# Attention's v projection as three rounded products over 128 weight columns

## What was changed

The rounded high part and the low rest now cover the v columns of the attention weights too. The parts of h are kept in a buffer of their own, `split_h`, with 64 columns per image (49 and 15 zeros) and two places each for high and low, so that chunks alternate. v takes two images (128 columns) of these parts as the stationary side and, per 128 rows of depth, multiplies high h by high and by low weights and low h by high weights: 12 products of 256 columns per half of v, in place of 8 fp32 ones with 64 stationary columns. q and k read 50 columns per image (400 in place of 392). The load of the LSTM weights waits for the last v in place of the last k; the buffer of parts is cleared and rounded once at the start; and the DMA scratch is made smaller.

```diff
@@ -134,6 +134,7 @@
...
+HALF_H = 2 * BC * TP
...
@@ -166,15 +167,16 @@
 
         alias = {}
         with ExitStack() as views_only:
-            for name, w in (("memory", 4 * N), ("hidden", 2 * N + 16), ("mixed", 2 * N), ("dec_sb", width(DEC_COLS)),
-                            ("lstm_sb", LSTM_COLS), ("enc_sb", width(ENC_COLS))):
+            for name, w in (("memory", 4 * N), ("hidden", 2 * N), ("mixed", 2 * N), ("dec_sb", width(DEC_COLS)),
+                            ("lstm_sb", LSTM_COLS), ("enc_sb", width(ENC_COLS)), ("split_h", 4 * HALF_H)):
                 alias[name] = views_only.enter_context(nc.sbuf_tensor(name + "_rounded", [P, w], F32R))
         memory = sb("memory", [P, 4 * N])
-        hidden = sb("hidden", [P, 2 * N + 16])
+        hidden = sb("hidden", [P, 2 * N])
         mixed = sb("mixed", [P, 2 * N])
         dec_sb = sb("dec_sb", [P, width(DEC_COLS)])
         lstm_sb = sb("lstm_sb", [P, LSTM_COLS])
         enc_sb = sb("enc_sb", [P, width(ENC_COLS)])
+        split_h = sb("split_h", [P, 4 * HALF_H])
         xn = sb("xn", [P, N])
         acc = sb("acc", [P, N])
         routed = sb("routed", [P, N // 4])
@@ -297,7 +299,7 @@
 
         enc_x = ([(mixed[:, x:x + 2 * CH], mixed[:, r:r + CH]) for x, r in
                   ((0, 2 * CH), (N, 3 * CH), (N + 2 * CH, N + 6 * CH), (N + 4 * CH, N + 7 * CH))]
-                 + [slots(lstm_sb, 4 * DF + 4 * CH + s * 3 * CH, 2, 1) for s in S4])
+                 + [slots(lstm_sb, 6 * DF + s * 3 * CH, 2, 1) for s in S4])
         enc_a = [slots(memory, s * N, 2, 2) for s in S4]
 
 
@@ -319,9 +321,11 @@
         (kz1, prob0, prob1, prob2, pt0, pt1, vodd, mx0, mx1, tot0, tot1, ot0, ot1, ot_hi, aow_hi, aow_lo), att_end = carve(
             memory, 0, 4 * CH, NH * TP, NH * TP, NH * TP, NH * T, NH * T, BC * 8 * 32, NH, NH, NH, NH, 2 * CH, 2 * CH,
             2 * CH, 2 * DF, 2 * DF)
-        (w_qk, hid_hi, hid_lo), _ = carve(lstm_sb, 0, 4 * DF, 2 * CH, 2 * CH)
-        w_qk3 = w_qk.rearrange("p (k n) -> p k n", k=2)
-        aiw3 = enc["aiw"].rearrange("p (k n) -> p k n", k=2)[:, :, 0:2 * DF]
+        w_qkv = lstm_sb[:, 0:6 * DF]
+        w_qkv3 = w_qkv.rearrange("p (k n) -> p k n", k=2)
+        aiw3 = enc["aiw"].rearrange("p (k n) -> p k n", k=2)
+        padded = [split_h[:, x * HALF_H:(x + 1) * HALF_H].rearrange("p (k b t) -> p k b t", k=2, b=BC) for x in range(4)]
+        hid_hi, hid_lo = padded[0:2], padded[2:4]
         assert att_end <= 4 * N
         (qs0, qs1, kz0), _ = carve(dec_sb, 0, 2 * CH + 16, 2 * CH + 16, 4 * CH)
         kz = [v.rearrange("p (m b o t) -> p m b o t", m=2, b=BC, o=2) for v in (kz0, kz1)]
@@ -380,7 +384,7 @@
                 sp.wait_ge(proj_kept, e * ALL_KEPT + 1)
                 sp.dma_start(enc_sb[:, :], encw[e]).then_inc(enc_in, 16)
 
-                sp.wait_ge(proj_kept, e * ALL_KEPT + KEPT["k", 1, NCH - 1])
+                sp.wait_ge(proj_kept, e * ALL_KEPT + KEPT["v", 1, NCH - 1])
                 sp.wait_ge(ro.sem, ro.before(1))
 
                 for c in S8:
@@ -560,24 +564,26 @@
                                               lambda k: aow_lo[:, k * DF + m * P:k * DF + (m + 1) * P],
                                               lambda k: tile(ot_hi, k), lambda k: tile(ot[c % 2], k))
                     elif name == "v":
-                        if m == 0:
-                            pe.wait_ge(en[min(c + 1, NCH - 1)].sem, en[min(c + 1, NCH - 1)].before(e, 1))
                         for pl in (0, 1):
+                            o = ps[:, 6 + m, pl * DF:(pl + 1) * DF]
                             for k in (0, 1):
-                                for h in (0, 1):
-                                    b0 = k * N + (BC * c + 2 * (2 * m + pl) + h) * T
-                                    last = mm(ps[64 * h:64 * h + 64, 6 + m, pl * DF:(pl + 1) * DF],
-                                              hidden[:, b0:b0 + TP],
-                                              enc["aiw"][:, k * 3 * DF + 2 * DF:(k + 1) * 3 * DF], k == 0, k == 1)
+                                image = 2 * (2 * m + pl)
+                                hi, lo = (rounded(v[c % 2][:, k, image:image + 2, :].rearrange("p b t -> p (b t)"))
+                                          for v in (hid_hi, hid_lo))
+                                w_hi_, w_lo_ = (rounded(w[:, k, 2 * DF:3 * DF]) for w in (w_qkv3, aiw3))
+                                mm(o, hi, w_hi_, k == 0, False)
+                                mm(o, hi, w_lo_, False, False)
+                                last = mm(o, lo, w_hi_, False, k == 1)
                     else:
                         if (name, m) == ("q", 0):
                             pe.wait_ge(qk_lo, e + 1)
                             pe.wait_ge(hid_rest, e * NCH + (c + 1))
                             held(pe)
                         at = (DF if name == "k" else 0) + m * P
-                        last = three_products(bank(6 + m), lambda k: w_qk3[:, k, at:at + P],
+                        last = three_products(bank(6 + m, BC * (T + 1)), lambda k: w_qkv3[:, k, at:at + P],
                                               lambda k: aiw3[:, k, at:at + P],
-                                              lambda k: tile(hid_hi, k), lambda k: tile(hid_lo, k))
+                                              lambda k: hid_hi[c % 2][:, k, :, 0:T + 1],
+                                              lambda k: hid_lo[c % 2][:, k, :, 0:T + 1])
                     last.then_inc(proj_run, 1)
 
                 half_slots, part_slots = e * (SCORE_SLOTS // 2), e * (SCORE_SLOTS // SETS)
@@ -801,7 +807,9 @@
 
 
             V.memset(avg[:, :], 1.0 / P)
-            V.memset(hidden[:, 2 * N:2 * N + 16], 0.0)
+            V.memset(split_h[:, :], 0.0).then_inc(h_clear, 1)
+            dve.wait_ge(h_clear, 1)
+            V.tensor_copy(rounded(split_h[:, :]), split_h[:, :])
             V.memset(vbd[:, :], 0.0)
             V.memset(routed[:, :], 0.0).then_inc(clear, 4)
             started = [(st.sem, st.start) for st in tk + gr + fi + [ro] + en + pr + su + de]
@@ -1193,10 +1201,10 @@
 
                 def round_hid(c):
 
-                    if c:
-                        act.wait_ge(proj_run, e * len(PROJECTIONS) + (AT["k", 1, c - 1] + 1))
+                    if c > 1:
+                        act.wait_ge(proj_run, e * len(PROJECTIONS) + (AT["v", 1, c - 2] + 1))
                     act.wait_ge(en[c].sem, en[c].before(e, 1))
-                    A(rounded(hid_hi).rearrange("p (k n) -> p k n", k=2), hid2[:, :, chunk(c)],
+                    A(rounded(hid_hi[c % 2][:, :, :, 0:T]), hid2[:, :, chunk(c)].rearrange("p k (b t) -> p k b t", t=T),
                       ACT.Copy).then_inc(hid_rounded, 1)
 
                 act.wait_ge(bias_products, e + 1)
@@ -1214,7 +1222,7 @@
                         act.wait_ge(de[c].sem, de[c].before(e))
                     if i:
                         act.wait_ge(ro.sem, ro.before(1))
-                        A(rounded(w_qk).rearrange("p (k n) -> p k n", k=2), aiw3, ACT.Copy).then_inc(qk_hi, 1)
+                        A(rounded(w_qkv3), aiw3, ACT.Copy).then_inc(qk_hi, 1)
                     for s in S4:
                         evac(en, e, i * STREAMS + s, "w1", enc_a[s][0], enc["b1"], ACT.Relu)
                     for s in S4:
@@ -1234,13 +1242,16 @@
 
                 part_slots = e * (SCORE_SLOTS // SETS)
 
+                def qk_bank(m):
+                    return bank(6 + m, BC * (T + 1)).rearrange("p (b t) -> p b t", b=BC)[:, :, 0:T]
+
                 def keep(name, m, c):
                     act.wait_ge(proj_run, e * len(PROJECTIONS) + (AT[name, m, c] + 1))
                     if name == "q":
-                        last = A(tile(qs[c % 2], m), bank(6 + m), ID, bias=q_bias[:, m:m + 1], scale=DH ** -0.5)
+                        last = A(tile(qs[c % 2], m).rearrange("p (b t) -> p b t", t=T), qk_bank(m), ID, bias=q_bias[:, m:m + 1], scale=DH ** -0.5)
                     elif name == "k":
                         for o in (0, 1):
-                            last = A(kz[c % 2][:, m, :, o, :], bank(6 + m).rearrange("p (b t) -> p b t", t=T), ID,
+                            last = A(kz[c % 2][:, m, :, o, :], qk_bank(m), ID,
                                      bias=k_bias[:, m, o:o + 1], scale=const["par"][:, o:o + 1])
                     elif name == "v":
                         last = v_places(c, m, 1, lambda o, i: A(o, i, ACT.Copy))
@@ -1398,8 +1409,8 @@
                 def rest_hid(c):
                     pool.wait_ge(hid_rounded, e * NCH + (c + 1))
                     held(pool)
-                    G.tensor_tensor(rounded(hid_lo).rearrange("p (k n) -> p k n", k=2), hid2[:, :, chunk(c)],
-                                    rounded(hid_hi).rearrange("p (k n) -> p k n", k=2),
+                    lo, hi = (rounded(v[c % 2][:, :, :, 0:T]) for v in (hid_lo, hid_hi))
+                    G.tensor_tensor(lo, hid2[:, :, chunk(c)].rearrange("p k (b t) -> p k b t", t=T), hi,
```

(6 more changed lines are left out.)

## The program it belongs to

```python
def _expert(x, p):
    ...
    h = _ln(jax.nn.relu(x @ ew1 + eb1) @ ew2 + eb2, eg, ebeta)
    qkv = h @ aiw + aib
    q, k, v = jnp.split(qkv, 3, axis=-1)
    q, k, v = (heads(q), heads(k), heads(v))
    attn = jax.nn.softmax(jnp.einsum('bhqd,bhkd->bhqk', q, k) * SCALE, axis=-1)
    o = jnp.einsum('bhqk,bhkd->bhqd', attn, v).transpose(0, 2, 1, 3).reshape(h.shape)
    h = o @ aow + aob
    hf = _lstm_dir(h, wif, whf, bf)
    ...
```

## The kernel as it stood

| | before |
|---|---|
| median time | 3256.24 us |
| profiled execution's own time | 3250.17 us |
| its span, first to last instruction | 3248.4 us |
| mean granted TensorE clock | 0.956 of full speed |
| PE (TensorE matmul) busy | 3000.8 us, 92% |
| DVE (VectorE) busy | 1793.3 us, 55% |
| ACT (ScalarE) busy | 1451.5 us, 45% |
| POOL (GpSimd) busy | 658.0 us, 20% |
| share of PE in the chain that ended last | 78% |

### Profiler output for the unedited kernel

How to read it: one execution, slowest core, us unless ns; L and a number is a source line. 1 busy time by engine, 2 the same in 40 slices (tenths; PEclk the granted TensorE clock), 3 DMA queues, 4 the chain that set the end, 5 groups by cost and what they waited for, 6 DMA issues and landing times.

```text
span 3248.4 us, 61213 instructions
## 1 busy us (share of the span) xinstructions
PE 3000.8 (92%) x23296; PEld 1763.4 (54%) x23296; DVE 1793.3 (55%) x2807; ACT 1451.5 (45%) x2792; POOL 658.0 (20%) x1081
## 2 busy tenths in 40 slices
PE   7638999999999999999999899999999899999996
PEld 3325763333795763333696773333597674333496
DVE  3673964444365974444355884444465784444455
ACT  2536752222467662222356673222356773222354
POOL 0011531111101541111100451111200452111100
PEclk9758999999999999999999999999999999999998
DMA  3000020000000010000000011000000011000000
GB/s 146 0 0 1 3 103 0 0 0 0 1 1 2 2 63 41 0 0 0 1 1 1 2 61 43 0 0 0 1 1 2 2 39 47 0 0 0 0 1 20
DMA packets 6882, 47.48 MB, mean 15 GB/s; under 512 B 672, under 2 KB 1320, under 8 KB 5032
## 3 DMA queue, kind: packets, MB, share of 16 engines
q1 hardware_dynamic: 6696, 44.83, 3.6%
HBM read 43.23 MB, written 1.61 MB: 14 GB/s over the span
## 4 chain that ended last, share of the span: by engine, by line
PE 78%; DVE 12%; ACT 6%; issue 4%; DMA 0%; POOL 0%; SPq 0%; ACTq 0%; POOLq 0%; DVEq 0%
PE ps L404 76%; DVE memory L959 2%; DVE memory L961 2%; DVE memory L970 2%; PE ps L619 1%; DVE memory L784 1%; ACT memory L1270 1%; ACT memory L1260 1%; DVE memory L972 0%; ACT dec_sb L1243 0%; ACT memory L1243 0%; DVE lstm_sb L789 0%; DVE memory L952 0%; DVE lstm_sb L936 0%; ACT L1112 0%
## 5 line engine op out<-in xcount | busy, mean ns | idle before, releaser
L404 PE MATMUL ps<-lstm_sb,hidden 128*64 128x512 f32 x6272 | 1379.3, 592 | 7.3 <-POOL hidden L1461 7.3
L404 PEld LDWEIGHTS ps<-lstm_sb,hidden 128*64 128x64 f32 x6272 | 443.2, 137 | 793.6 <-issue 683.1
L1307 ACT ACTIVATE hidden<-ps 128x512 f32<-128x512 f32 x196 | 117.0, 597 | 723.4 <-PE ps L404 719.3
L1455 POOL COPY memory<-hidden 128x128 f32 (+1 forms) x196 | 80.3, 410 | 1204.0 <-DVE hidden L1018 1204.0
L1005 DVE TENSOR_TENSOR cell<-cell,hidden 128x256 f32<-128x256 f32 x196 | 83.3, 425 | 331.0 <-ACT hidden L1307 331.0
L1439 POOL TENSOR_TENSOR memory<-memory 128x784 f32<-128x784 f32 x128 | 194.8, 1522 | 262.8 <-DVE memory L972 262.8
L992 DVE COPY ps<-bias 128x1024 f32<-128x1024 f32 x200 | 243.1, 1217 | 0.4
L404 PE MATMUL ps<-lstm_sb_rounded,hidden_rounded 128*128 128x392 f32 x768 | 227.9, 344 | 2.2 <-ACT memory L1112 2.2
L1007 DVE TENSOR_TENSOR hidden<-hidden 128x256 f32<-128x256 f32 x196 | 83.3, 425 | 210.4 <-ACT hidden L1309 210.4
L404 PE MATMUL ps<-mixed_rounded,hidden_rounded 128*128 128x392 f32 x576 | 175.0, 369 | 19.9 <-DVE memory_rounded L1045 17.9
L404 PE MATMUL ps<-lstm_sb_rounded,dec_sb_rounded 128*128 128x392 f32 x544 | 185.7, 341 | 0.0
(11 more groups left out here) (270 smaller groups left out, 5025.8 us busy)
## 6 DMA issues: line engine op xcount, KB each, us to landing
lstm_sb<-in_lstmw SPq DMA_DIRECT2D x4, 4096.0 KB, 13.7
dec_sb<-in_decw SPq DMA_DIRECT2D x4, 1926.5 KB, 7.0
memory<-in_patches SPq DMA_DIRECT2D x4, 1568.0 KB, 15.9
enc_sb<-in_encw SPq DMA_DIRECT2D x4, 1416.0 KB, 10.6
mixed<-in_patches SPq DMA_DIRECT2D x4, 784.0 KB, 16.4
bias<-in_lstmb SPq DMA_DIRECT2D x4, 512.0 KB, 14.4
out<-acc SPq DMA_DIRECT2D x1, 1568.0 KB, 5.2
lstm_sb<-in_tokw SPq DMA_DIRECT2D x1, 676.5 KB
```

The source lines that it names most:

```text
L404: return pe.matmul(o, l, r, start=start, stop=stop, **kw)
L1307: A(gate[:, 0:2 * DF], ps[:, 2 * par, :], ACT.Sigmoid).then_inc(gates, 1)
```

## Timing with the edit

The kernel now needs 0.59% less time.

The changed kernel took 3236.84 us (median of 4 runs, 3235.75 to 3237.45) against 3255.82 us before (4 runs, 3253.29 to 3257.77): a ratio of 0.9941, 95% interval 0.9927 to 0.9955. It is faster by 19.0 us, between 15 and 24 us.

What follows compares the result with a forecast made beforehand. TensorE's v products were taken to bound the v slots, with VectorE limiting the gain: 3.6 us per expert, 14 us for four, against 1 us for q and k, gave 3243 us, range 3234 to 3256 us.

Steps and rivals of the forecast that it cites:

- the two v terms: v slots of each expert: 4 x 0.33 us plus 3 x 0.75 us, 3.6 us per expert, 14 us for four.
- the loss in q and k: q and k products: 8 more columns each, about 3 ns a product, 1 us counted on the path.
- That v is on the chain, and that a rounded product of 256 columns costs about 0.12 us: v slots: waits run through TensorE and both halves of v; a rounded 256-column product takes about 0.12 us.
- The way to a slower kernel: v's products keep 0.18 us, weight load setting the pace; 56 halves grow about 0.25 us each, about 3270 us; slower: 0.10.
- What a half of v gives back: TensorE in v slots: a half falls from 1.95 to about 1.5 us, some 0.4 us; up to 0.8 us a slot.
- That VectorE follows only in part: v slots: VectorE's copy of v's second half waits only 0.33 us for TensorE, so VectorE won't follow the whole 0.8 us.
- How much each v slot gains: Per expert: about 0.33 us in each of the first four v slots, about 0.75 us in each of the last three.
- That q and k lose almost nothing: Every q and k product: 8 more columns cost about 3 ns each, 1 us in all on the path.
- That the v ahead of the loop gives nothing: Before the loop: no gain, as ScalarE is busy without pause to the first exponential, including a 1.28 us table load.
- That the later load of the LSTM weights and the clearing at the start cost nothing: Kernel start and LSTM weight load: clearing falls beside other work; weights asked for a slot later still land in time.

## Afterwards

### Why the prediction was right, and where its sizes were off

The forecast was 3243 us, with a range of 3234 to 3256 us and a chance of 0.72 of a faster kernel. Measured were 3236.84 us, 19.0 us less (15 to 24 us), where 13 us had been forecast. That the number lies so near is in part luck: the two v terms were forecast at 3.6 us an expert and came to 5.4 us, and the loss in q and k was forecast at 0.25 us an expert and came to some 0.8 us, the other way.

**Main cause.** v's products lay on the chain of waits through TensorE in the slots that hold v (a slot is one step of attention, from one maximum of the scores to the next), and a half of v became shorter: 1.47 us in place of 1.88 us, and from the first transposes of such a slot to the scores of the next one TensorE needs 3.81 us in place of 4.93 us. With v alone put back to fp32 (and its weights no longer split into parts) and the rest of the change kept, the kernel took 3260.39 us, against 3254.98 us for the kernel before, so nothing else in the change gives time. Four experts' slots together lost 16.2 us in the profiled executions (148.9 to 149.2 us each before, 144.9 to 145.0 us after).

**That v is on the chain, and that a rounded product of 256 columns costs about 0.12 us: right.** The trace shows 0.115 to 0.12 us, and a half of v as long as forecast (1.47 us, forecast 1.5 us). The way to a slower kernel, in which a weight load of fixed length keeps every product at 0.18 us, did not occur. For back-to-back products at the full clock the Trainium skill ("TensorE: Matmul & The Clock Gate", section "Wait — 56ns, not 53.3ns?") gives the columns over 2.4 GHz and about 2.5 ns; by that 256 columns would take an estimated 109 ns. This trace's 115 to 120 ns are 5 to 10% more, and the measurement decides.

**What a half of v gives back: mis-sized.** The prediction counted 0.4 us a half, the products alone. It left out what the fp32 form paid around the transposes ahead of each half: the second half began 0.58 us after the transposes had started and now begins after 0.35 us, the first after 0.41 us in place of 0.59 us. The first half itself is shorter by 0.41 us, the second, up to the scores of the next slot, by 0.30 us (1.58 us in place of 1.88 us). So a v slot loses 1.12 us on TensorE, where 0.8 us were forecast. The Trainium skill ("FP8 and Floating Point Precision", section "TensorE Precision Notes") says that true fp32 goes through the array four times; the trace before agrees if two products are taken together: 8 of 64 by 256 took 1.88 us, so a pair, which covers the same 128 by 256 as one rounded product of 0.12 us, took 0.47 us, four times as long. The records alone don't show it, as each fp32 product leaves two.

**That VectorE follows only in part: right, and the step that the forecast stands on.** Of 1.12 us less on TensorE a v slot got 0.52 us (first four of an expert) or 1.10 us (last three). In the first four VectorE is never idle after the change. Leaving out of the changed kernel the 1.36 us of reciprocal there took these slots from 6.25 to 5.71 us and the kernel to 3227.20 us; the same cut in the kernel before left them at 6.77 us and the kernel at 3255.91 us. The limit moved from TensorE to VectorE. With a third of v's products removed from the changed kernel, the reciprocal in place, the first four slots kept their 6.25 us, and the last three went to 5.17 us, where VectorE was never idle either.

**How much each v slot gains: mis-sized.** Forecast were 0.33 us for the first four and 0.75 us for the last three, measured 0.52 and 1.10 us. In the first four the 0.52 us are the wait of 0.33 us that was counted, and about 0.2 us more: v's second copy starts 0.18 us after the start of the short reciprocal ahead of it, where it was 0.58 us, which is 0.07 us beyond the wait, and the two copies take 0.78 us each, where they took 0.85 us. Why the copies are shorter is not shown; with v put back to fp32 the first of them took 0.78 us too. The slower k products give 0.12 us of it back, so over a chunk of four slots the gain is 0.40 us. In the last three the first copy came 0.61 us earlier relative to the slot, not 0.4 us, for the reason above; the k and the q slot of the last two chunks give back 0.14 us each, so over such a chunk the gain is 0.83 us.

**That q and k lose almost nothing: the step that failed.** The prediction gave 3 ns a product for 8 more columns. Three products of q or k, 0.54 us apart before, were 0.58 us apart after: 13 ns each. The cause is not the columns. Reading 400 columns without a stride (so that padding stands in for some patches) brought three products to 0.53 us and the k slot from 4.16 to 4.05 us, where it was 4.04 us before the change. Reading 50 of every 64 fp32 columns costs TensorE 7 to 9% here. By that variant it takes 0.11 to 0.13 us of each chunk but the one of slots 16 to 20, 0.6 us of an expert's slots, and 0.2 us more ahead of the first maximum (8.96 us from the first q product, 8.75 us without the stride): some 3.3 us in four experts, where 1 us had been allowed.

**That the v ahead of the loop gives nothing: right.** The first maximum came 0.5 us earlier and the slot behind it took 0.77 us more: ScalarE's row of work before the first exponential decides, and it now starts later, because q and k are slower. From an expert's first q product to its second maximum it took 14.76 us before and 15.04 us after; with a third of v's products removed it stayed at 15.0 us, and with q and k read without a stride it fell to 14.81 us.

**That the later load of the LSTM weights and the clearing at the start cost nothing: right.** From the last maximum to the first gate the profile shows 22.7 to 23.0 us in both kernels. VectorE was through with the clearing at 11.9 us, and the first product waited for a DMA until 14.25 us.

**Not counted.** The last slots (28 to 31) took 12.5 to 12.8 us before and 12.17 us after, 1.9 us in four experts. Before the change TensorE pauses, waiting for nothing that the profile shows, for 0.81 to 1.09 us in the middle of the scores of slot 29 in each expert, here in the first:

```profile
452.01 0.38 PE L404 MATMUL ps<-memory,dec_sb 32*64 32x98 f32 x2 [0.98 <-issue]
```

After it there is no such pause in these slots. With v put back to fp32 and the rest of the change kept it is there again in all four experts (0.80 to 1.33 us), so the later load of the LSTM weights did not remove it; with a third of v's products removed it stands in slot 30 of three experts (0.77 to 1.91 us). What causes it stays open. Outside the slots the profiled executions differ by 2.4 us the other way, most of it between the last LSTM gate and the next expert's first maximum (decoder and encoder). The granted clock of the decoder's first 14 us is 0.76 in both, but lies otherwise (0.73 and 0.78 in its two halves before, 0.80 and 0.71 after); whether that is the cause was not tested. So the difference of the medians, 19.0 us, is not settled to the microsecond: the profiled pair differs by 13.8 us, its slots by 16.2 us, and the interval of the ratio begins at 15 us.

### What to carry to other kernels

Before crediting a shorter piece of TensorE work, read the other engine's row in the same slot: the idle time ahead of the instructions that consume the products is most of what can be gained before that engine's own program is the limit (here 0.52 us gained for 0.33 us of idle time, 1.10 us for 1.43 us), and its order (here a reciprocal ahead of a copy) decides how much it is. Price a matmul phase from start to start, with the transposes and weight loads between, and not from its products alone. When a layout is padded for one consumer, look at what the stride does to the others; if those can read without it, the padding may be kept for the one that needs it.

### What the runs showed of the hardware

- A moving operand of 8 runs of 50 fp32 columns at a distance of 64 took 0.193 us a product, 400 columns in one run 0.177 us, both rounded, with 128 stationary columns.
- Less work on TensorE went with a lower granted clock; that the one caused the other is not shown. With a third of v's products removed the mean clock was 0.951 to 0.952 in four runs, where the changed kernel has 0.958, and a saving of 5.4 us in the late v slots (12 of 0.45 us) left no trace in the median (3238.55 us against 3236.84 us). In the first expert it stood at 0.57 of full speed in the first 10 us of the slots and 0.50 in the next 5 us, where the changed kernel has 1.00 and 0.66, and the slots there took up to 1.24 us longer. With q and k read without a stride and v whole the mean was 0.954, and the clock stood at 0.63 and 0.72 in the same place; there slots 0 to 4 took only 0.1 to 0.2 us more than in the other experts.
- TensorE's issue can stand still for 0.7 to 1.9 us at a granted clock of 1.00, waiting for nothing that the profile shows, in the last slots of attention, in some of these kernels and not in others. One such pause made 1.91 us of a slot that took 2.50 us longer; it is not a loss of clock.
- The granted clock also moves stages that no edit touches. From the last LSTM gate to the next expert's first maximum it took 216.6 to 220.4 us over seven profiled executions of different variants, and the stretch between attention and the LSTM 22.7 to 23.3 us at a granted clock of 1.00 and 24.3 to 24.7 us at 0.93; kernels with v in fp32 are among the slow ones too. Differences of a few microseconds between kernels like these are therefore better read in the slots than in the total.
